# An adjacency-weighted sum on eight cores: the two halves of x times v made for four tiles at once, and a quarter of the edges on ScalarE

### What is the reference?

```python
h = x @ W.T + b_W
e = (h @ a1)[:, None] + (h @ a2)[None, :] + b_a[0]
e = where(e > 0, e, 0.2 * e)
scores = where(adj > 0, e, NEG_INF)
out = layernorm(x + softmax(scores, axis=1) @ h)
```

### Which lines change?

The products of x and v of a quad, four tiles with two factors each (128 x 1032 floats), are made by one VectorE multiplication into a new f32 buffer, ahead of the pairs that use them. One ScalarE copy rounds all of them to f16 (the high parts), and one VectorE subtraction makes the low parts. From pair 5 on, in every odd pair, ScalarE makes the edges of the second tile; VectorE makes the rest. VectorE makes the signs of pair 0. The first quad's parts are made ahead of the first edges. The x groups 1 to 3 are loaded earlier, scores are made 12 pairs ahead rather than 10, the mask ring has 7 slots rather than 8, and the addition of `rest_of_rows` moves from pair 26 to the end of the last pair. Repeated context is left out:

```diff
...
-MASK_RING = 8
+MASK_RING = 7
 PART_RING = 8
 FIRST = 2
 LAST = 6
-AHEAD = 10
+AHEAD = 12
+QUAD = 4
+PROD_RING = 2
+SHARED = 5
...
-        parts = sb("parts", [P, PART_RING, PAIR, 2, PARTS], F16)
+        parts = sb("parts", [P, PART_RING * PAIR, 2, PARTS], F16)
...
+        prod = sb("prod", [P, PROD_RING, QUAD, 2, DA], F32)
...
         SCORES_AT = [[] for p in range(PAIRS)]
-        for t in range(GROUP, 4 * GROUP):
-            SCORES_AT[t // 4 - 2].append(t)
+        for t in range(GROUP, 2 * GROUP):
+            SCORES_AT[0].append(t)
+        for t in range(2 * GROUP, 4 * GROUP):
+            SCORES_AT[t // 4 - 3].append(t)
         for t in range(4 * GROUP, TILES):
             SCORES_AT[t // PAIR - AHEAD].append(t)
-        X_AFTER = [1, 3, 5] + [g * PPG - AHEAD + 1 for g in range(4, GROUPS)]
-        SQUARES_AFTER = [g * PPG + 1 for g in range(GROUPS)]
+        X_AFTER = [0, 1, 3] + [g * PPG - AHEAD + 1 for g in range(4, GROUPS)]
+        SQUARES_AFTER = [3] + [g * PPG + 1 for g in range(1, GROUPS)]
+        PRODUCT_AT = {2: 2, 3: 3}
+        PRODUCT_AT.update({2 * q - 4: q for q in range(4, QUADS)})
+        HIGH_AT = {3: 2}
+        HIGH_AT.update({2 * q - 2: q for q in range(3, QUADS)})
+        SCALES_AT = {1: 1, 3: 2}
+        SCALES_AT.update({g * PPG - 5: g for g in range(3, GROUPS)})
+        FACTORS_AT = {1: 1, 3: 2}
+        FACTORS_AT.update({g * PPG - 6: g for g in range(3, GROUPS)})
+        def on_scalar(p):
+            return p >= SHARED and p % 2 == 1
+        def act_edges_before(p):
+            return sum(on_scalar(n) for n in range(p))
+        def quad_parts(q, at):
+            first = q * QUAD % (PART_RING * PAIR)
+            return parts[:, first:first + QUAD, :, at:at + DA]
...
                         sp.wait_ge(edge_done, p - ADJ_RING + 1)
+                        if act_edges_before(p - ADJ_RING + 1):
+                            sp.wait_ge(act_edge_done, act_edges_before(p - ADJ_RING + 1))
...
-            def high_parts(t):
-                p = t // PAIR
-                act.wait_ge(vk_done, t // GROUP + 1)
-                if p >= PART_RING:
-                    act.wait_ge(pair_done, p - PART_RING + 1)
-                for m in range(2):
-                    nc.scalar.mul(parts[:, p % PART_RING, t % PAIR, m, 0:DA], x_all[:, t, :], vk[:, m, t:t + 1]).then_inc(hi_done, 1)
+            def high_parts(q):
+                act.wait_ge(prod_done, q + 1)
+                if 2 * q >= PART_RING:
+                    act.wait_ge(pair_done, 2 * q + 2 - PART_RING)
+                nc.scalar.copy(quad_parts(q, 0), prod[:, q % PROD_RING, :, :, :]).then_inc(hi_done, 1)
+            def shared_edges(p):
+                edges_room(act, p)
+                nc.scalar.activation(edge8[:, p % SIGN_RING, R:PAIR * R], adj_ring[:, p % ADJ_RING, R:PAIR * R], ACT.Sign,
+                                     bias=half[:], scale=-1.0).then_inc(act_edge_done, 1)
...
+            column_factors(0)
+            high_parts(0)
             own_scores_out(0)
             own_scores_out(1)
-            column_factors(0)
+            high_parts(1)
             act.wait_ge(s1_sb, 2)
+            act.wait_ge(consts, 4)
             for p in range(PAIRS):
-                if p % PPG == (2 if p < PPG else 1) and p // PPG + 1 < GROUPS:
-                    column_factors(p // PPG + 1)
-                for k in range(PAIR):
-                    signs(p, k)
-                for k in range(PAIR):
-                    high_parts(p * PAIR + k)
+                if p >= 1:
+                    for k in range(PAIR):
+                        signs(p, k)
+                if on_scalar(p):
+                    shared_edges(p)
+                if p in FACTORS_AT:
+                    column_factors(FACTORS_AT[p])
+                if p in HIGH_AT:
+                    high_parts(HIGH_AT[p])
...
-                pe.wait_ge(lo_done, 2 * (t + 1))
+                if t % QUAD == 0:
+                    pe.wait_ge(lo_done, t // QUAD + 1)
...
-            def low_parts(t):
-                p = t // PAIR
-                if p >= PART_RING:
-                    dve.wait_ge(pair_done, p - PART_RING + 1)
-                for m in range(2):
-                    dve.wait_ge(hi_done, 2 * t + m + 1)
-                    hi, lo = (parts[:, p % PART_RING, t % PAIR, m, at:at + DA] for at in (0, DA))
-                    nc.vector.scalar_tensor_tensor(lo, x_all[:, t, :], vk[:, m, t:t + 1], hi, ALU.mult, ALU.subtract).then_inc(lo_done, 1)
+            def product(q):
+                some = slice(q * QUAD, (q + 1) * QUAD)
+                dve.wait_ge(vk_done, q * QUAD // GROUP + 1)
+                if q >= PROD_RING:
+                    dve.wait_ge(lo_done, q - PROD_RING + 1)
+                nc.vector.tensor_tensor(prod[:, q % PROD_RING, :, :, :],
+                                        x_all[:, some, :].rearrange("p t (a d) -> p t a d", a=1).to_broadcast([P, QUAD, 2, DA]),
+                                        vk[:, :, some].rearrange("p m (t a) -> p t m a", a=1).to_broadcast([P, QUAD, 2, DA]),
+                                        ALU.mult).then_inc(prod_done, 1)
+            def low_parts(q):
+                dve.wait_ge(prod_done, q + 1)
+                if 2 * q >= PART_RING:
+                    dve.wait_ge(pair_done, 2 * q + 2 - PART_RING)
+                dve.wait_ge(hi_done, q + 1)
+                nc.vector.tensor_tensor(quad_parts(q, DA), prod[:, q % PROD_RING, :, :, :], quad_parts(q, 0), ALU.subtract).then_inc(lo_done, 1)
+            def first_signs(k):
+                nc.vector.tensor_scalar(sign[:, 0, k * R:(k + 1) * R], s1_row[:], s2_neg[:, k:k + 1], -1.0,
+                                        ALU.is_gt, ALU.mult).then_inc(first_sign, 1)
...
+                cols = slice(0, R if on_scalar(p) else PAIR * R)
+                nc.vector.tensor_scalar(edge[:, p % SIGN_RING, cols], adj_ring[:, p % ADJ_RING, cols], 0.0, float(EDGE),
...
+            column_scales(0)
+            product(0)
+            product(1)
+            low_parts(0)
             first_edges(0)
-            column_scales(0)
             first_edges(1)
             dve.wait_ge(first_edge, PAIR)
             dve.engine_nop().then_inc(edge_done, 1)
-            row_scores()
+            dve.wait_ge(s1_sb, 2)
+            first_signs(0)
+            first_signs(1)
             for p in range(PAIRS):
                 whole = slice(0, WORDS)
-                dve.wait_ge(sign_done, (p + 1) * PAIR)
+                if p == 0:
+                    dve.wait_ge(first_sign, PAIR)
+                else:
+                    dve.wait_ge(sign_done, p * PAIR)
                 dve.wait_ge(edge_done, p + 1)
+                if on_scalar(p):
+                    dve.wait_ge(act_edge_done, act_edges_before(p + 1))
...
-                low_parts(p * PAIR)
-                low_parts(p * PAIR + 1)
                 if p == 0:
+                    row_scores()
                     edges(p + 1)
-                if p % PPG == (2 if p < PPG else 1) and p // PPG + 1 < GROUPS:
-                    column_scales(p // PPG + 1)
+                if p in PRODUCT_AT:
+                    product(PRODUCT_AT[p])
+                if p % 2 == 1 and (p + 1) // 2 < QUADS:
+                    low_parts((p + 1) // 2)
                 column_scores(SCORES_AT[p])
+                if p in SCALES_AT:
+                    column_scales(SCALES_AT[p])
                 if p == PPG + 3:
                     row_factors()
-                if p == PAIRS - 6:
+                if p == PAIRS - 2:
+                    range_flag_parts()
+                    range_over_first()
+                if p == PAIRS - 1:
                     rest_of_rows()
...
```

More of the change, by code:

```diff
@@ L66, in gat_rows @@
     PAIRS, PPG = TILES // PAIR, GROUP // PAIR
+    QUADS = TILES // QUAD
     WORDS = PAIR * R // 4
@@ L153, in gat_rows @@
             "sign_done", "edge_done", "pos_done", "neg_done", "pair_done", "acc_done"))
-        first_edge = sem("first_edge")
+        first_edge, first_sign, prod_done, act_edge_done = (sem(n) for n in ("first_edge", "first_sign", "prod_done", "act_edge_done"))
         s1_col_step, u_arg, u_exp = sem("s1_col_step"), sem("u_arg"), sem("u_exp")
@@ L417, in tile_sums @@
                 mask = lambda m: masks8[:, p % MASK_RING, m, at:at + P]
-                part = lambda m, lo, hi: parts[:, p % PART_RING, t % PAIR, m, lo:hi]
+                part = lambda m, lo, hi: parts[:, t % (PART_RING * PAIR), m, lo:hi]
                 nc.tensor.matmul(acc_pos(b), mask(0), part(0, 0, PARTS), start=(t == 0), stop=(t == TILES - 1), skip_group_check=True)
@@ L574, in edges @@
                 edges_room(dve, p)
-                nc.vector.tensor_scalar(edge[:, p % SIGN_RING, :], adj_ring[:, p % ADJ_RING, :], 0.0, float(EDGE),
+                cols = slice(0, R if on_scalar(p) else PAIR * R)
+                nc.vector.tensor_scalar(edge[:, p % SIGN_RING, cols], adj_ring[:, p % ADJ_RING, cols], 0.0, float(EDGE),
```

### Where does the old version spend its time?

The page is one execution under the profiler, slowest core; times in us unless marked ns, Lnnn a source line. Parts: engine busy times, 40 slices in busy tenths (PEclk is TensorE's granted clock), DMA queues, the critical chain, the costliest instruction groups (busy, mean ns, idle before and its releaser), DMA issues.

```text
span 167.2 us, 4385 instructions; the slowest of 8 cores (164.5 to 167.2 us)
## 1 busy us (share of the span) xinstructions
PE 146.5 (88%) x1614; PEld 127.7 (76%) x1614; DVE 145.5 (87%) x483; ACT 128.1 (77%) x259; POOL 1.1 (1%) x10
## 2 busy tenths in 40 slices
PE   5899988499889999999999999999999992899720
PEld 1569577399879898999898899989999981799610
DVE  4424983999999999999999999999999999559970
ACT  3118928979999999999999999999999942144420
POOL 2000000000000000000000000000000000000000
PEclk9999999789999999999999999999999997599975
DMA  5989999999999999999999999999961000000110
GB/s 52 240 249 367 323 302 342 320 327 336 331 331 322 341 325 328 327 319 316 323 326 329 343 341 327 337 337 325 335 221 43 4 0 0 4 0 18 51 51 24
DMA packets 7658, 39.88 MB, mean 239 GB/s; under 512 B 848, under 2 KB 2128, under 8 KB 3664
## 3 DMA queue, kind: packets, MB, share of 16 engines
q1 hardware_dynamic: 7632, 39.56, 72.7%
HBM read 39.03 MB, written 0.52 MB: 237 GB/s over the span
## 4 chain that ended last, share of the span: by engine, by line
DVE 64%; DMA 10%; issue 10%; ACT 5%; PE 4%; SPq 3%; DVEq 1%
DVE parts L566 19%; DVE edge L575 17%; DVE masks L580 10%; DMA adj_ring<-adj_t 10%; DVE scrap L533 6%; DVE masks L585 4%; ACT sign L285 3%; PE psum L420 2%; PE psum L422 2%; ACT parts L295 2%; DVE y L699 1%; DVE o L722 1%; DVE stats L704 1%; SPq L219 1%; SPq L214 1%
## 5 line engine op out<-in xcount | busy, mean ns | idle before, releaser
L420 PE MATMUL psum<-parts,masks 128*128 128x258 f16 x512 | 122.4, 278 | 10.0 <-DVE parts L566 10.0
L422 PE MATMUL psum<-parts,masks 128*128 128x129 f16 x1024 | 122.7, 225 | 0.0
L422 PEld LDWEIGHTS psum<-parts,masks 128*128 128x128 fp8e4 x1024 | 101.9, 99 | 8.2 <-issue 0.3
L285 ACT ACTIVATE sign<-s_row,s_neg 128x1024 int8<-128x1024 f32 x64 | 69.6, 1136 | 0.0
L420 PEld LDWEIGHTS psum<-parts,masks 128*128 128x128 fp8e4 x512 | 51.3, 100 | 14.0 <-DVE masks L585 9.3
L295 ACT ACTIVATE parts<-x_all,vk 128x129 f16<-128x129 f32 x128 | 40.7, 394 | 0.0
L575 DVE TENSOR_SCALAR edge<-adj_ring 128x2048 uint8<-128x2048 int32 x31 | 38.1, 1230 | 0.5 <-DMA adj_ring<-adj_t 0.5
L566 DVE SCALAR_TENSOR_TENSOR parts<-x_all,vk,parts 128x129 f16<-128x129 f32 x128 | 36.7, 357 | 0.0
L580 DVE SCALAR_TENSOR_TENSOR masks<-edge,sign 128x512 uint32<-128x512 uint32 x32 | 22.3, 696 | 2.6 <-ACT sign L285 2.6
L585 DVE SCALAR_TENSOR_TENSOR masks<-edge,masks 128x512 uint32<-128x512 uint32 x32 | 22.2, 695 | 0.1
L533 DVE SCALAR_TENSOR_TENSOR scrap<-x_all,w_row 128x128 f32<-128x128 f32 x64 | 15.5, 290 | 0.0
(11 more groups left out here) (80 smaller groups left out, 63.6 us busy)
## 6 DMA issues: line engine op xcount, KB each, us to landing
adj_ring<-adj_t SPq DMA_DIRECT2D x31, 1024.0 KB, 24.2
x_all<-x_groups SPq DMA_DIRECT2D x8, 516.0 KB, 25.2
adj_ring<-adj_t SPq DMA_DIRECT2D x2, 512.0 KB, 10.9
xt_own<-x_t SPq DMA_DIRECT2D x1, 512.0 KB, 7.6
x_rows<-x_own SPq DMA_DIRECT2D x1, 512.0 KB, 26.1
out<-o SPq DMA_DIRECT2D x8, 64.0 KB, 1.6
par<-params SPq DMA_DIRECT2D x1, 128.0 KB, 25.9
par<-params SPq DMA_DIRECT2D x1, 66.0 KB, 2.9
```

What stands on the lines that cost most here:

```text
L285: nc.scalar.activation(sign[:, p % SIGN_RING, k * R:(k + 1) * R], s1_row[:], ACT.Sign, bias=s2_neg[:, t:t + 1], scale=-1.0).then_inc(sign_ ...
L420: nc.tensor.matmul(acc_pos(b), mask(0), part(0, 0, PARTS), start=(t == 0), stop=(t == TILES - 1), skip_group_check=True)
L422: last = nc.tensor.matmul(acc_neg(b), mask(1), part(1, lo, lo + DA), start=False, stop=(t == TILES - 1 and lo > 0), skip_group_check=True)
```

### What were the times without the change?

| what | before |
|---|---|
| time, median of 3 runs (lowest to highest) | 168.94 us (168.51 to 170.84) |
| the profiled execution: its own time, and the span of its slowest core | 169.1 us, 167.2 us |
| spans of the eight cores | 164.5 to 167.2 us |
| busy: TensorE, VectorE, ScalarE | 146.5, 145.5, 128.1 us |
| moved by DMA | 39.88 MB |

### What was predicted before the run?

The prediction took VectorE to bound the kernel from 40 us on, TensorE close behind. 168.9 us less 8.7 for VectorE's earlier delivery and less 3 for the clock gave about 157 us, range 152 to 164.

### What happened to the run time?

Run time went down by 6.3%.

| what | before | after |
|---|---|---|
| time, median (lowest to highest) | 169.25 us (168.51 to 170.84) | 158.78 us (158.45 to 158.94) |
| ratio, 95% interval | | 0.9372 (0.9336 to 0.9408) |
| the profiled execution: its own time, and the span of its slowest core | 169.1 us, 167.2 us | 158.94 us, 157.2 us |
| busy: TensorE, VectorE, ScalarE | 146.5, 145.5, 128.1 us | 138.5, 142.4, 119.1 us |
| VectorE has made all that the last pair needs | 143.0 us | 133.25 us |

A forecast was written before the change was run, and what follows sets the result against it.

The forecast's parts named there:

- VectorE bounds the kernel before, with TensorE close behind: From 40 us on VectorE was the limit: from 100 to 120 us it is busy 20.00 us, TensorE 19.79.
- TensorE then sets the pace at about 3.7 us a pair: After the change TensorE's pace becomes the limit, about 3.7 us a pair, from 257 matmuls in 20 us, 48 a pair.
- the edges give VectorE 7.6 us: On VectorE, 14 odd pairs lose half their edges, a pair costing 1230 ns and a half 690: 7.6 us.
- the product and the subtraction cost VectorE as much as the old low parts, about 36.5 us: On VectorE, 32 new passes over 1032 elements take about 36.5 us, against 36.7 for the old low parts: no gain.
- ScalarE loses some 9 us and keeps up: ScalarE loses 40.7 us of high parts, gets 16 copies and 14 edges, 31.5 us in all, and should keep up.
- the addition for the rows, 1.14 us: On VectorE's chain, this addition moves behind the last pair, so 1.14 us counts towards earlier delivery.
- about 3 us come back from the clock: At TensorE's end, 8.43 us of work at clock 0.72 would be 6.1 at full clock; blocks behind gain a little.
- the early stage changes nothing for the sum: At the start, earlier x loads delay the first adjacency tiles but early ScalarE waits shrink; both were set to zero.
- the handovers between VectorE and ScalarE might cost 0.3 us a pair: Strongest way to the other side: new waits over 30 pairs lose 9 us, the clock still drops, about 169 us.
- The sum of 11.7 us: The whole forecast gain: 8.7 us from VectorE and 3 from the clock, taken off 168.9 us.
- the 8.7 us forecast: VectorE delivers its last pair about 8.7 us earlier, from the edges' 7.6 us and the addition's 1.14.

### Why was the prediction right, and which terms were mis-sized?

The main cause of the 10.5 us: 7.8 us of edge work left VectorE, which held up TensorE, and went to ScalarE, where the copy of a whole quad (four tiles) had made room for it. ScalarE was busy for all of 40 to 130 us before, and with the copies but without the edges for 70.5 of these 90 us. With VectorE making all the edges again and all else kept, the kernel took 164.91 us rather than 158.78, so about 6 us hang on the edges. With the edges on ScalarE but the parts still made tile by tile, it took 176.62 us against 168.57 before. Neither half of the change brings the result alone: the first leaves 3.7 us of gain, the second loses 8.

Point by point:

- **That VectorE bounds the kernel before, with TensorE close behind, and that TensorE then sets the pace at about 3.7 us a pair.** Right, though ScalarE was as full as VectorE before (20.00 of the 20 us from 100 to 120), which this step leaves out. After the change TensorE's last wait for VectorE in the sums ends at 44.74 us. From 100 to 120 us it is busy in all 20.00 us and does 266 matmuls, which at 48 to a pair is 3.61 us a pair. At the 3.7 us of the prediction TensorE would have kept the pace that it had before and gained at the end alone; the 3.61 put it 16 groups of three matmuls ahead by 138 us, which is 3.7 us.
- **That the edges give VectorE 7.6 us.** Right: VectorE's edges went from 38.1 to 30.3 us. In time they are worth less, about 6.1 us.
- **That the product and the subtraction cost VectorE as much as the old low parts, about 36.5 us.** Slightly too favourable. Their busy time is 39.1 us against 36.7. A pass takes 1226 ns and its successor starts 1.14 us after it, so 32 passes do make 36.5 us from start to start. But four of the old passes took 1.05 us by that measure, 33.6 us in all; the prediction set the one measure against the other. Only the number of passes fell, from 128 to 32: 128 passes of 129 elements became 32 passes of 1032, twice the elements. The Trainium skill, "VectorE: DVE Perf Modes", section "The perf-mode tier table (the rule you actually need)", says that an f32 operation on two tensors runs at half the rate of one on a tensor and a scalar; the trace agrees for elements of four bytes: 1226 ns for 1032 elements of the product, 1230 ns for 2048 of the edges, which read int32.
- **That ScalarE loses some 9 us and keeps up.** Right: it is busy for 119.1 us after 128.1, though 2.3 us of this loss are the signs of pair 0, which went to VectorE and which the prediction did not count. An edge pass took 1136 ns and not 1.05 us, with its successor 1.04 us after it. The edge takes its bias from a tensor and the copy, 1054 ns for 1032 elements, has none. The Trainium skill, "ScalarE: Activation LUTs", section "What ACT_TABLE_LOAD costs", says that each such operand adds about 93 ns; the trace agrees in size, as the two rows differ by 82 ns, for 8 elements fewer.
- **That the addition for the rows, 1.14 us, counts because it leaves the chain.** Wrong as a term of the sum: with the addition put back the kernel took 158.52 us, no longer than without. Once the edges are gone from VectorE, its last mask is ready 1.06 us before TensorE needs it; with the addition back TensorE waited 0.13 us for it, which does not show in the time.
- **That about 3 us come back from the clock.** Right in kind, too large. With TensorE kept running in the two last waits of the kernel before, and nothing else changed, 1.9 us came back. The part of the estimate that came from rows, 8.43 us of work less 6.1, is 2.3 us, and the trace has 2.4 (12 groups of three matmuls took 0.43 rather than 0.23 us); both lie within the 1.0 to 2.4 us of that run's interval. What was too large is the rest, which was added for the blocks behind it: from 150 to 157 us the clock was back at 1.00.
- **That the early stage changes nothing for the sum.** Not quite. From 8 to 40 us VectorE stood idle for 8.4 us before and 3.0 us after, since the first two quads' products and pair 0's signs fill a wait, and the scores of x group 1 come in one piece, so that ScalarE's factors start at 21.2 us rather than 25.9. That more than offsets the 2.4 us that the product and subtraction cost more. With all the edges on VectorE but the rest of the change kept, VectorE's last mask still came 3 us earlier than the kernel before delivered: 1.14 of it is the addition, and the start is the likeliest reason for the rest; it was not tried by itself.
- **That the handovers between VectorE and ScalarE might cost 0.3 us a pair.** They did not: after the change none of VectorE's masks, edges or parts waited for ScalarE, and ScalarE waited for products three times, 3.0 us in all. They do cost without the quad's copy: with the edges on ScalarE and the parts made tile by tile, VectorE waited 13.7 us for ScalarE's edges and signs.

The sum of 11.7 us was 1.2 us too much, and that it came so near is partly luck. Tried in runs, its terms are smaller: about 6.1 us for the edges rather than 7.6, nothing for the addition rather than 1.1, and 1.9 for the clock rather than 3. That is 8.0 us. The other 2.5 of the 10.5 must come from what the prediction set at nothing, the start above all; no run shows that by itself, and terms that were measured in different kernels need not add up.

VectorE itself delivered 9.75 us earlier, more than the 8.7 us forecast, but the sum took such a gain as time one for one, and TensorE's pace did not pass it all on: besides the clock, 3.7 us by 138 us and 3.6 us of idle time after it, 7.3 in all. TensorE's last matmul of the sums came 10.2 us earlier, and what follows it takes 10.2 us before and 10.4 after.

### What carries over to other kernels?

When two engines are both full, look at the pair of changes, not at each: batching the parts gave VectorE nothing (39.1 us rather than 36.7), but it freed the time on ScalarE that paid for the work taken off VectorE. Count what a move takes off the slowest engine only as far as the pace of the next one, and leave out terms that end up beside it, as the 1.14 us of the addition did. Here two waits of TensorE near the end of its work, 4.0 us together, cost about half as much again through its clock (1.9 us), so a few matmuls that change nothing are worth trying in such a place.

### What did the runs show of the hardware that was not expected?

- In these traces TensorE's clock fell behind the longer waits near the end and not behind the shorter: in the kernel before, with 2.67 and 1.33 us of waiting near the end, it was granted 0.64 of full speed as the mean from 138 to 146 us, and with VectorE making all the edges of the changed kernel, and waits of 0.31 and 1.14 us, it kept 1.00. Matmuls on zeros in the two waits of the kernel before, which add nothing to the sums, held it at 1.00 over the same stretch.
- A pass of 1032 elements on VectorE takes the same 1226 ns as product into f32 and as subtraction into f16; that the product repeats one operand along its last dimension cost nothing that shows.
